# Attention's last head groups and the reload of the inputs, in a fused AdaLN, attention and expert-FFN kernel

## The chip, the cores and the metric

The kernel runs on one core of one Trainium2 chip. Its time is the device time of one execution in microseconds (us). Before the change, the median of three runs is 682.12 us, from 680.97 to 682.19.

## What is computed

Everything is float32, with batch 32, sequence 128 and width 128, and 16 heads of 8. Two recurrent scans of 128 steps stand around an attention with relative positions, and a mixture of 8 experts with 2 choices per row ends it:

```python
x = x + attn(cond(cond_1024, x))          # cond: h = tanh(h * leak + sigmoid(h Wh' + z_t Wz' + b) * z_t)
x = x + ffn(cond2(x, cond_1024))          # cond2: h = tanh(x_t Wx + b + h Wh)

# inside attn, per batch b and head h
scores = (q k' + q . rel_k[q - k]) / sqrt(8)
attn   = softmax(scores)
out    = attn v + attn . rel_v[q - k]     # w1 + w2
return out @ Wo.T + bo

# ffn: router softmax, top 2 of 8, gelu experts of width 512
```

The two terms of `out` matter here: w1 is called the value product, w2 the relative value product.

## The kernel before

The program has three blocks. All engines meet at the end of each block.

1. The first scan, with the projections and the relative scores hidden beside it (0 to about 217 us in the profile).
2. Attention (L496, about 217 to 421 us). A step S of 64 treats one half of the heads of one batch. TensorE makes content scores (L566), turns scores (L579), makes value products (L594) and relative value products (L603), and turns the values (L616). VectorE adds the scores and finds maxima (L673) and transposes (L693). GpSimd subtracts the maxima (L515) and accumulates into `TOT` (L524, L531, L535). ScalarE takes the exponentials (L731) and copies banks (L739, L751). `TOT` lies in the memory of `hs`, so the profile calls it hs. `OT` lies in `q_all`, `xT` and `k_all` share one memory, too.
3. The second scan (`column_products`, L420, with `ACT h L1128`), with routing beside it, and then the expert tiles (L1089, L1110). The second scan's 128 steps form a chain of matmul and tanh.

Four batches form a group of relative value products. The group's 128 matmuls run in four jobs (`relative_product`, 64 instruction records per job), each into one bank. ScalarE copies each bank into `w2e` (`copy_relative`, L739). VectorE transposes blocks of 32 x 32 of one batch's share of `w2e` into `w2q` (`turn_relative`, L693), GpSimd multiplies it by the reciprocal of the softmax's sum (L531) and adds it to `TOT` (L535). One such share is a piece n, of 32 in all. Piece n adds to the lower half of the first index of `TOT` where n is even, and to the upper half where n is odd. For the groups before the last one all this lies between other steps. For the last group it stands alone, behind the last step:

```python
for n in range(GB * (NG - 1), GB * NG):     # GpSimd: pieces 28 to 31
    add_relative(n, B)
```

TensorE then waits for all pieces (`s_acc2` at 32), turns the totals with 32 transposes over four banks (L656), which ScalarE (L758) and VectorE (L719) copy into `OT` by turns, and makes the first inputs of the second scan from `OT` and `wf`.

SyncE issues the loads: one load of relative scores per step into a ring of four (`s2t`, L158), the keys of a group (L150), and, behind the last step's load, the whole of the transposed inputs into `xT` (2 MB, L508), which overwrites the keys. At the head of the third block it loads `packed` (the router's weights and small tables, L931) and the residual rows `x1r` (2 MB, L932). Semaphores named in the code order all engines. No scheduler takes part: the order of the code is the order on each engine.

## Time and profile before

| | us |
|---|---|
| median of the runs | 682.12 |
| lowest, highest | 680.97, 682.19 |
| the profiled execution, first to last instruction | 714.4 |
| TensorE busy | 592.5 (83%) |
| VectorE busy | 435.9 (61%) |
| GpSimd busy | 404.6 (57%) |
| ScalarE busy | 392.0 (55%) |
| granted TensorE clock, mean | 0.912 |

The profiled execution is 32.3 us longer than the median of the runs. The profile gives no time of it beyond the span. Engines are called PE (TensorE), PEld (its weight loads), DVE (VectorE), ACT (ScalarE), POOL (GpSimd) and SP (SyncE). "x" counts instruction records; "idle before <-R" says how long the engine stood still and what released it; "issue" is a wait for nothing that the profile shows. A granted clock of 1.00 is TensorE's higher level (2.4 GHz), 0.50 its lower one (1.2 GHz).

### The profile page before, as it was taken

How to read it: one execution, taken by the hardware profiler on the slowest of the kernel's cores; microseconds unless marked ns; L12 is line 12 of the kernel's file. 1: busy time of each engine (PE TensorE's matmuls, PEld its weight loads, DVE VectorE, ACT ScalarE, POOL GpSimd, SP SyncE). 2: the span in 40 equal slices, each digit the busy share in tenths (PEclk: the TensorE clock that was granted, in tenths of full speed). 3: DMA queues.
4: the chain of work that ended last, by engine and by line, in shares of the span. 5: the costliest groups of instructions: out<-in, count | busy, mean ns of one | idle time of the engine just before them, and what ended most of it. 6: DMA issues, size and time to landing. Idle time of an engine off the chain costs nothing. (4 is left out here: it accounts for less than half of the span.)

```text
span 714.4 us, 27247 instructions
## 1 busy us (share of the span) xinstructions
PE 592.5 (83%) x10479; PEld 449.8 (63%) x10479; DVE 435.9 (61%) x2041; ACT 392.0 (55%) x1112; POOL 404.6 (57%) x459
## 2 busy tenths in 40 slices
PE   2888888888779999999998767777767987799993
PEld 1556555555567776776766643433335977799992
DVE  1666666666557777777866325455565744355777
ACT  4666666666414555555554423222325866689883
POOL 4444555544428888898877421444443677656552
PEclk9999999999989999999999978555556999999997
DMA  7355656554596776667666033332111223222653
GB/s 256 120 208 210 225 194 224 214 207 180 222 275 181 215 205 182 192 199 197 190 174 210 4 137 106 112 122 68 36 52 38 58 81 85 71 63 73 217 176 111
DMA packets 111946, 108.73 MB, mean 152 GB/s; under 512 B 7136, under 2 KB 85472, under 8 KB 111440
## 3 DMA queue, kind: packets, MB, share of 16 engines
q1 hardware_dynamic: 107120, 97.66, 42.9%
q0 software_dynamic: 4320, 8.89, 3.7%
q8 instruction: 80, 1.31, 0.9%
q10 hardware_dynamic: 384, 0.52, 0.2%
q14 instruction: 42, 0.34, 0.2%
HBM read 59.43 MB, written 45.52 MB: 147 GB/s over the span
## 5 line engine op out<-in xcount | busy, mean ns | idle before, releaser
L515 POOL TENSOR_TENSOR sc<-sc,mx 128x1024 f32<-128x1024 f32 x64 | 121.0, 1897 | 46.8 <-DVE mx L673 46.8
L406 POOL TENSOR_SCALAR QD<-q_all,mask 128x128 f32<-128x128 f32 x126 | 88.5, 714 | 98.5 <-DVE pre L361 95.2
L673 DVE CUSTOM_DVE_ANT_0 sc<-banks,s2t 128x128 f32<-128x128 f32 x512 | 112.0, 286 | 43.5 <-PE banks L566 42.1
L1213 POOL DMA_INDIRECT expert_outputs<-yr,xr x71 | 75.5, 1063 | 60.6 <-issue 33.3
L1198 POOL DMA_INDIRECT expert_inputs<-rows,slotu x64 | 64.0, 1000 | 70.1 <-ACT h L1128 64.7
L731 ACT ACTIVATE PT<-banks 128x512 f32<-128x512 f32 x128 | 69.6, 596 | 60.5 <-PE banks L579 60.5
L1146 ACT ACTIVATE hid<-banks,w1b 128x128 f32<-128x128 f32 x284 | 80.7, 367 | 23.3 <-PE banks L1089 18.0
L352 DVE COPY s2stage<-banks 128x512 f32<-128x512 f32 (+1 forms) x90 | 76.6, 852 | 16.6 <-PE banks L253 16.6
L1128 ACT ACTIVATE h<-banks,bias 128x32 f32<-128x32 f32 x128 | 36.8, 287 | 87.3 <-PE banks L420 78.8
L253 PE MATMUL banks<-RK,QD 32*128 32x128 f32 x1024 | 78.5, 454 | 3.9 <-DVE s2stage L352 0.9
L1110 PE MATMUL banks<-w2b,hid 128*128 128x128 f32 x568 | 76.9, 279 | 5.7 <-ACT hid L1146 5.4
L1089 PE MATMUL banks<-xt,w1b 128*128 128x128 f32 x568 | 76.1, 278 | 0.2 <-DVE xt L1437 0.2
L1110 PEld LDWEIGHTS banks<-w2b,hid 128*128 128x128 f32 x568 | 69.9, 194 | 7.6 <-ACT hid L1146 6.5
L579 PEld LDWEIGHTS banks<-ident,sc 128*128 128x128 f32 x512 | 55.7, 142 | 27.6 <-issue 14.2
L420 PEld LDWEIGHTS banks<-h,wh 128*32 128x32 f32 x1016 | 24.9, 134 | 73.5 <-ACT h L1128 64.3
L420 PE MATMUL banks<-h,wh 128*32 128x32 f32 x1016 | 41.0, 241 | 36.2 <-ACT h L1128 32.8
L579 PE MATMUL banks<-ident,sc 128*128 128x128 f32 x512 | 70.4, 281 | 0.1
L219 PEld LDWEIGHTS banks<-hs,wh 128*32 128x32 f32 x1016 | 25.6, 140 | 71.1 <-ACT hs L312 71.1
L361 DVE TENSOR_TENSOR_SCAN pre<-xz,gl 128x64 f32<-128x64 f32 x128 | 37.4, 292 | 53.9 <-ACT gl L309 53.9
L1089 PEld LDWEIGHTS banks<-xt,w1b 128*128 128x128 f32 x568 | 69.7, 193 | 0.7 <-DVE xt L1437 0.6
L253 PEld LDWEIGHTS banks<-RK,QD 32*128 32x128 f32 x1024 | 61.1, 318 | 9.8 <-issue 7.8
L219 PE MATMUL banks<-hs,wh 128*32 128x32 f32 x1016 | 42.6, 251 | 28.8 <-ACT hs L312 25.4
(145 smaller groups left out, 1065.5 us busy)
## 6 DMA issues: line engine op xcount, KB each, us to landing
s_scratch<-s2stage SPq DMA_DIRECT2D x32, 1024.0 KB, 4.8
s2t<-s_scratch SPq DMA_DIRECT2D x64, 512.0 KB, 4.8
xr<-expert_inputs SPq DMA_DIRECT2D x71, 64.5 KB
xz<-in_xz SPq DMA_DIRECT2D x8, 512.0 KB, 5.8
yb<-expert_outputs SPq DMA_DIRECT2D x16, 256.0 KB
w2all<-in_w2b SPq DMA_DIRECT2D x8, 320.0 KB
w1a<-in_w1b SPq DMA_DIRECT2D x8, 258.0 KB
k_all<-in_xT SPq DMA_DIRECT2D x1, 2048.0 KB, 10.4
```

Of the source, the lines that this page charges most:

```text
L219: mm = pe.matmul(ps[bank][at, lo:hi], w[:, at], moving, start=first, stop=last, tile_position=(0, 32 * c), skip_group_check=True)
L253: mm = pe.matmul(ps[4 + j][:, tl * T:(tl + 1) * T], QD[G % 3][32 * j:32 * j + 32, tl].rearrange("p h b -> p (h b)"), relk_window(j, t), st ...
L352: dve.tensor_copy(stage[G % SETS][:, lo:hi].rearrange("p g q k -> p (g q k)"), banks[:, (4 + lo) * BANK:(4 + hi) * BANK]).then_inc(s_s2c, 1)
L406: op = pool.tensor_scalar(QD[G % 3][:, :, h, :], q_all[:, :, quad(G)].rearrange("p b t -> p t b"), mask[:, h:h + 1], None, ALU.mult)
L515: pool.tensor_tensor(sc[U % RING][:], sc[U % RING][:], mx[U % RING][:].unsqueeze(2).broadcast_to([P, HH, T]), ALU.subtract)\
L579: mm = pe.transpose(blocked[:, j // 2, j % 2], sc[U % RING][:, 4 * x + j, :], ident[:])
L673: op = dve.tensor_tensor_reduce(out=sc[r][:, h, :], in0=ps[2 * (U % 2) + h // 4][:, h % 4 * T:(h % 4 + 1) * T], in1=s2t[r][:, h, :], scale ...
L731: act.activation(pairs[:, 2 * (2 * u + x):2 * (2 * u + x) + 2], ps[4 + x][:].rearrange("p (a r) -> p a r", a=2), ACT.Exp, scale=DH ** -0.5 ...
L1089: mm = pe.matmul(ps[2 + k % 2][:, f * P:(f + 1) * P], w1b[k % 2][:, f * P:(f + 1) * P], xt[k % 2][:], start=True, stop=True)
L1110: mm = pe.matmul(ps[4 + k % 2][:, 0:D], hid[k % 2][:, f, :], w2b[k % 2][:, f * D:(f + 1) * D], start=(f == 0), stop=(f == FC - 1))
L1146: op = act.activation(hid[k % 2][:, f, :], ps[2 + k % 2][:, f * P:(f + 1) * P], ACT.Gelu, bias=w1b[k % 2][:, FF + f:FF + f + 1])
L1213: pool.indirect_dma_start(yg_dram, bass.IndirectOffsetOnAxis(xr[k][:, D:].bitcast(U32), 0), yr[k][:], None).then_inc(s_ys[k], 16)
```

## The change

- **Transposes from the banks.** ScalarE's last four copies into `w2e` are gone. VectorE transposes the last four pieces out of the four banks, with a stride of 64 elements. Each has its own target (`last_turned`: both `w2q` and two of the `sc` tiles).
- **Shared pieces, in another order.** `LAST` is 28, 30, 29, 31. GpSimd normalises and adds the first three, VectorE the fourth.
- **Totals in halves.** TensorE waits for pieces 28 and 30 before the first 16 transposes and for 29 and 31 before the other 16. They go over eight banks (`TOT_BANKS`), and only the last one waits for a copy. The matmuls of the first inputs no longer wait for ScalarE's copies.
- **Reload in pieces.** Two pieces of 256 KB of `xT` go behind the score loads 58 and 60. The other 1.5 MB goes at the head of the third block, ahead of `x1r`; the second scan waits for it at its step 22. `packed` moves into the memory of the key blocks and is loaded at the end of attention.
- The even chunks of the second scan use bank 4 in place of bank 0, and `positions` the other way round.

```diff
+            XT_AT = (NU - 6, NU - 4)
+            LAST = (B - 4, B - 2, B - 3, B - 1)
+            TOT_BANKS = (5, 6, 7, 0, 1, 2, 3, 5)
...
+            last_turned = [w2q[0], w2q[1]] + [sc[i][:].rearrange("p h k -> p (h k)")[:, 0:H * 32]
+                                              .rearrange("p (h r) -> p h r", r=32) for i in range(2)]
...
                         if U % UG == UG // 2 and 0 < U // UG < NG - 1:
                             sp.wait_ge(s_s1, UG * (U // UG))
                             load_keys(sp, U // UG + 1)
-                    for i in range(2):
-                        sp.wait_ge(s_kb[i], NG // 2 * 16 * QUAD)
-                    sp.dma_start(xT[:], a["xT"]).then_inc(s_xb, 16)
-                    sp.wait_ge(s_xb, 16)
+                        if U in XT_AT:
+                            m = XT_AT.index(U)
+                            for i in range(2):
+                                sp.wait_ge(s_kb[i], NG // 2 * 16 * QUAD)
+                            sp.dma_start(xT[:, m * TC:(m + 1) * TC, :], a["xT"][:, m * TC:(m + 1) * TC, :]).then_inc(s_xb, 16)
+                    sp.wait_ge(s_s1, NU)
+                    sp.dma_start(packed, a["packed"]).then_inc(s_rin, 16)
...
-                    for n in range(GB * (NG - 1), GB * NG):
-                        add_relative(n, B)
+                    for i in range(GB - 1):
+                        add_relative(B - GB + i, B, LAST[i], last_turned[i])
...
-                    pe.wait_ge(s_e2, JOBS)
-                    pe.wait_ge(s_xb, 16)
+                    pe.wait_ge(s_exp, 2 * NU)
+                    pe.wait_ge(s_xb, 16 * len(XT_AT))
                     inputs_of_scan2(pe, 0, wx2, xT, 0, TC, True)
                     pe.wait_ge(s_acc1, B)
-                    pe.wait_ge(s_acc2, B)
+                    pe.wait_ge(s_acc2, B - 2)
+                    pe.wait_ge(s_e6, w1_copied(B - 1))
+                    pe.wait_ge(s_wn, B)
                     for c in range(NG):
-                        if c >= 4:
-                            pe.wait_ge(s_otd if c % 2 else s_ot, c // 2 - 1)
-                        turned = ps[4 + c % 4][:].rearrange("p (t b) -> p b t", b=GB)
+                        if c == 3:
+                            pe.wait_ge(s_w2t, B)
+                        if c == NG // 2:
+                            pe.wait_ge(s_acc2, B - 1)
+                            pe.wait_ge(s_accd, 1)
+                        if c == NG - 1:
+                            pe.wait_ge(s_ot, 1)
+                        turned = ps[TOT_BANKS[c]][:].rearrange("p (t b) -> p b t", b=GB)
...
-                    dve.wait_ge(s_e2, JOBS)
-                    for n in range(GB * (NG - 1), GB * NG):
-                        turn_relative(n)
+                    dve.wait_ge(s_w2, JOBS * NG)
+                    products = banks[:, 0:JOBS * BANK].rearrange("p (q n) -> p n q", n=GBH)
+                    for i in range(GB):
+                        if i < 2:
+                            dve.wait_ge(s_acc2, B - GB - 1 + i)
+                        n = LAST[i]
+                        dve.transpose(last_turned[i][:], products[:, n % GB * H:(n % GB + 1) * H, :]).then_inc(s_w2t, 1)
+                    n = LAST[-1]
+                    held = last_turned[-1][:, :, 0:DH]
+                    dve.wait_ge(s_w2t, B)
+                    dve.tensor_tensor(held, held, rec[:, n * H:(n + 1) * H].unsqueeze(2).broadcast_to([P, H, DH]), ALU.mult)\
+                        .then_inc(s_lastn, 1)
...
+                    to = TOT[:, n % 2 * H:(n % 2 + 1) * H, n // 2, :]
+                    dve.tensor_tensor(to, to, held, ALU.add).then_inc(s_accd, 1)
...
-                    for k in range(JOBS):
-                        copy_relative(NG - 1, k, k, s_e2)
...
-                sp.dma_start(packed[:], a["packed"]).then_inc(s_rin, 16)
+                sp.dma_start(xT[:, XT0:, :], a["xT"][:, XT0:, :]).then_inc(s_xc, 16)
                 sp.dma_start(x1r[:], a["xrow"]).then_inc(s_xrow, 16)
...
+                            if m == 1 and j == 6:
+                                pe.wait_ge(s_xc, 16)
```

VectorE at attention's end, before the change; L693 is `turn_relative`, L719 the copy of the turned totals:

```order
L687 TENSOR_TENSOR wn<-banks,rec 128x128 [waits value_products_added,reciprocals_ready]
L693 STREAM_TRANSPOSE w2q<-w2e 128x512 [waits relative_value_products_added,last_relative_products_copied]
L693 STREAM_TRANSPOSE w2q<-w2e 128x512 [waits relative_value_products_added] x3
L719 COPY q_all<-banks 128x128x4 [waits attention_outputs_turned] x4
L496 UNCONDITIONAL_BRANCH
```

VectorE at the same place, after the change:

```order
L717 TENSOR_TENSOR wn<-banks,rec 128x128 [waits value_products_added,reciprocals_ready]
L750 STREAM_TRANSPOSE w2q<-banks 128x512 [waits relative_value_products_added,relative_value_products_ready]
L750 STREAM_TRANSPOSE w2q<-banks 128x512 [waits relative_value_products_added]
L750 STREAM_TRANSPOSE sc<-banks 128x512 x2
L754 TENSOR_TENSOR sc<-sc,rec 128x16x8 [waits relative_value_products_turned]
L759 TENSOR_TENSOR hs<-hs,sc 128x16x8 [waits value_products_added,last_relative_products_normalised]
L762 COPY q_all<-banks 128x128x4 [waits attention_outputs_turned] x4
L512 UNCONDITIONAL_BRANCH
```

The wait for ScalarE's copies is gone, the last two transposes wait for nothing of GpSimd, and two instructions for the fourth piece stand ahead of the copies.

TensorE's transposes of the totals, before (L656) and after (L686):

```order
L656 MATMUL banks<-ident,hs 128x128 [waits relative_value_products_added,value_products_added]
L656 MATMUL banks<-ident,hs 128x128 x15
L656 MATMUL banks<-ident,hs 128x128 [waits attention_outputs_copied]
L656 MATMUL banks<-ident,hs 128x128 x3
L656 MATMUL banks<-ident,hs 128x128 [waits attention_outputs_copied_by_vector]
```

```order
L686 MATMUL banks<-ident,hs 128x128 [waits product_bank_copied,value_products_normalised,relative_value_products_added,value_products_added]
L686 MATMUL banks<-ident,hs 128x128 x11
L686 MATMUL banks<-ident,hs 128x128 [waits relative_value_products_turned]
L686 MATMUL banks<-ident,hs 128x128 x3
L686 MATMUL banks<-ident,hs 128x128 [waits last_relative_products_added,relative_value_products_added]
L686 MATMUL banks<-ident,hs 128x128 x11
L686 MATMUL banks<-ident,hs 128x128 [waits attention_outputs_copied]
```

The one wait for all totals became two, and four waits for copies became one.

SyncE's queue from the last loads of attention to the head of the third block, before and after; in_xT is the input that `xT` (k_all) is loaded from:

```order
L158 DMA s2t<-s_scratch 128x8x128 [waits scores_summed_and_maxima_ready] x11
L508 DMA k_all<-in_xT 128x4096 [waits key_blocks_loaded1,key_blocks_loaded0]
L496 UNCONDITIONAL_BRANCH [waits inputs_loaded_again]
L929 UNCONDITIONAL_BRANCH [waits barrier_Pool_Activation_PE_DVE_SP_release]
L931 DMA packed<-in_packed 128x697
L932 DMA x1r<-in_xrow 128x4096
```

```order
L159 DMA s2t<-s_scratch 128x8x128 [waits scores_summed_and_maxima_ready] x6
L526 DMA k_all<-in_xT 128x512 [waits key_blocks_loaded1,key_blocks_loaded0]
L159 DMA s2t<-s_scratch 128x8x128 [waits scores_summed_and_maxima_ready] x2
L526 DMA k_all<-in_xT 128x512 [waits key_blocks_loaded1,key_blocks_loaded0]
L159 DMA s2t<-s_scratch 128x8x128 [waits scores_summed_and_maxima_ready] x3
L528 DMA kb_home<-in_packed 128x697 [waits content_scores_ready]
L512 UNCONDITIONAL_BRANCH [waits router_inputs_loaded,inputs_loaded_again]
L965 UNCONDITIONAL_BRANCH [waits barrier_Pool_Activation_PE_DVE_SP_release]
L967 DMA k_all<-in_xT 128x3072
L968 DMA x1r<-in_xrow 128x4096
```

One transfer of 2 MB became two of 256 KB inside attention and one of 1.5 MB ahead of `x1r`, and `packed` moved ahead of the meeting of the engines.

## Rows read from the trace of the kernel before

**Rows 1.** Busy time of each engine by stretch, with clock and DMA share.

```profile
core 0: us, PE busy (x) PEld busy (x) DVE busy (x) ACT busy (x) POOL busy (x), PEclk, DMA share, GB/s
...
409.25:421.30 12.05, 7.48 (x48) 5.46 (x48) 5.47 (x8) 2.39 (x4) 3.29 (x8) 0.86 0.00 0
```

**Rows 2.** TensorE's timeline at attention's end: start, us, work, idle before it.

```profile
388.08 0.51 PE L603 MATMUL banks<-PT,relv 128*8 128x64 f32 x19 [2.98 <-issue]
...
404.09 2.02 PE L603 MATMUL banks<-PT,relv 128*8 128x64 f32 x128 [0.81 <-issue]
407.54 1.02 PE L603 MATMUL banks<-PT,relv 128*8 128x64 f32 x57 [1.44 <-issue]
409.25 1.07 PE L420 MATMUL banks<-k_all,wx 128*32 128x512 f32 x8 [0.69 <-ACT w2e L739]
413.77 5.35 PE L656 MATMUL banks<-ident,hs 128*128 128x128 f32 x32 [3.46 <-POOL hs L535]
419.91 1.06 PE L420 MATMUL banks<-q_all,wf 128*32 128x512 f32 x8 [0.78 <-DVE q_all L719]
```

**Rows 3.** ScalarE's timeline, attention's end and the second scan's first steps.

```profile
401.59 0.60 ACT L751 ACTIVATE w1e<-banks 128x512 f32<-128x512 f32 x1 [1.30 <-PE banks L594]
...
408.60 0.60 ACT L739 ACTIVATE w2e<-banks 128x512 f32<-128x512 f32 x1 [1.94 <-PE banks L603]
...
424.44 0.29 ACT L1128 ACTIVATE h<-banks,bias 128x32 f32<-128x32 f32 x1 [0.44 <-PE banks L420]
425.19 0.29 ACT L1128 ACTIVATE h<-banks,bias 128x32 f32<-128x32 f32 x1 [0.45 <-PE banks L420]
426.23 0.29 ACT L1128 ACTIVATE h<-banks,bias 128x32 f32<-128x32 f32 x1 [0.75 <-PE banks L420]
```

**Rows 4.** VectorE's timeline at attention's end.

```profile
409.23 1.30 DVE L693 STREAM_TRANSPOSE w2q<-w2e 128x512 f32<-128x512 f32 x2 [5.56 <-ACT w2e L739]
...
419.16 0.69 DVE L719 COPY q_all<-banks 128x512 f32<-128x512 f32 x1 [0.18 <-PE banks L656]
```

**Rows 5.** GpSimd's timeline at attention's end: first and last of eight instructions.

```profile
410.02 0.41 POOL L531 TENSOR_TENSOR w2q<-w2q,rec 128x128 f32<-128x128 f32 x1 [5.82 <-DVE w2q L693]
...
413.18 0.45 POOL L535 TENSOR_TENSOR hs<-hs,w2q 128x128 f32<-128x128 f32 x1
```

**Rows 6.** VectorE's groups by form: count, busy us, mean ns of one, idle before.

```profile
L1437 DVE COPY xt<-banks 128x128 f32<-128x128 f32 x71 | 19.9, 281 | 4.4 <-PE banks L1082 2.9 <-issue 1.3
...
L343 DVE TENSOR_SCALAR q_all<-banks,cols 128x128 f32<-128x128 f32 x32 | 13.5, 422 | 0.0
...
L687 DVE TENSOR_TENSOR wn<-banks,rec 128x128 f32<-128x128 f32 x32 | 9.3, 292 | 1.1
```

**Rows 7.** Busy time by stretch around TensorE's changes of clock (columns of rows 1).

```profile
410.45:413.87 3.42, 0.10 (x1) 0.13 (x2) 1.51 (x3) 0.00 (x0) 2.88 (x7) 1.00 0.00 0
413.87:417.29 3.42, 3.42 (x17) 3.42 (x18) 0.69 (x1) 1.19 (x2) 0.00 (x0) 0.50 0.00 0
...
420.70:424.11 3.41, 1.84 (x56) 0.81 (x56) 0.00 (x0) 1.15 (x4) 0.00 (x0) 1.00 0.55 176
```

**Rows 8.** DMA queues, 376.0 to 385.5 us: packets, MB; then an issue's us to landing.

```profile
q1 hardware_dynamic: 2993, 2.82, 87.5%
...
k_all<-in_xT SPq DMA_DIRECT2D x1, 2048.0 KB, 10.4
```

**Rows 9.** DMA queues, 385.5 to 388.1 us.

```profile
q1 hardware_dynamic: 58, 0.72, 66.5%
q8 instruction: 1, 0.02, 2.9%
```

**Rows 10.** DMA queues, 395.5 to 401.3 us, nothing moves.

```profile
DMA packets 0, 0.00 MB, mean 0 GB/s; under 512 B 0, under 2 KB 0, under 8 KB 0
```

**Rows 11.** DMA queues and landings, 422.0 to 431.0 us, the second scan's head.

```profile
q8 instruction: 2, 0.03, 2.2%
...
x1r<-in_xrow SPq DMA_DIRECT2D x1, 2048.0 KB, 9.4
```

More of the change, by code:

```diff
@@ L76, in sba @@
             return att.enter_context(nc.sbuf_tensor(name, shape, dt))
-        KB = [sba(f"KB{i}", [P, QUAD, QUAD, T]) for i in range(2)]
+        kb_home = sb("kb_home", [P, 2, QUAD * QUAD * T])
+        KB = [kb_home[:, i].rearrange("p (h b t) -> p h b t", h=QUAD, b=QUAD) for i in range(2)]
         HH = H // 2
@@ L394, in _ @@
                 for i in range(2):
-                    pool.memset(KB[i][:], 0.0).then_inc(s_kz, 1)
+                    pool.memset(kb_home[:, i], 0.0).then_inc(s_kz, 1)
                 pool.wait_ge(s_att_in, 16 * 4)
@@ L424, in inputs_of_scan2 @@
         def inputs_of_scan2(pe, m, w, columns, lo, n, first):
-            return column_products(pe, m % 2, lo * B, (lo + n) * B, w,
+            return column_products(pe, SB[m % 2], lo * B, (lo + n) * B, w,
                                    columns[:, m * TC + lo:m * TC + lo + n, :], first and lo == 0, False)
+        SEG = NCH * E
+        widths = {"rwT": E, "upper": P, "iota": E, "ebase": E, "marks": E * MT, "hops": 2 * SEG, "turns": 2,
+                  "padid": E + NULL, "destf": 2 * JT, "bo": D}
+        packed = kb_home[:].rearrange("p i x -> p (i x)")[:, 0:sum(widths.values())]
+        s_rin = sem("router_inputs_loaded")
+        s_xc = sem("later_inputs_loaded_again")
+        XT0 = 2 * TC
+        SB = (4, 1)
         with ExitStack() as st4:
@@ L476, in build @@
             s_otd = sem("attention_outputs_copied_by_vector")
+            s_lastn = sem("last_relative_products_normalised")
+            s_accd = sem("last_relative_products_added")
             s_in = sem("first_inputs_of_scan2_ready")
@@ L505, in _ @@
                             load_keys(sp, U // UG + 1)
-                    for i in range(2):
-                        sp.wait_ge(s_kb[i], NG // 2 * 16 * QUAD)
-                    sp.dma_start(xT[:], a["xT"]).then_inc(s_xb, 16)
-                    sp.wait_ge(s_xb, 16)
+                        if U in XT_AT:
[5 more added lines that the diff above has]
+                    sp.dma_start(packed, a["packed"]).then_inc(s_rin, 16)
+                    sp.wait_ge(s_xb, 16 * len(XT_AT))
+                    sp.wait_ge(s_rin, 16)
                 @block.gpsimd
@@ L524, in add_value, with add_relative @@
                         pool.tensor_tensor(TOT[:, b], TOT[:, b], wn[b % 2][:], ALU.add).then_inc(s_acc1, 1)
-                    def add_relative(n, values):
+                    def add_relative(p, values, n=None, held=None):
+                        n = p if n is None else n
+                        held = w2q[p % 2] if held is None else held
                         to = TOT[:, n % 2 * H:(n % 2 + 1) * H, n // 2, :]
-                        turned = w2q[n % 2][:, :, 0:DH]
-                        pool.wait_ge(s_w2t, n + 1)
+                        turned = held[:, :, 0:DH]
+                        pool.wait_ge(s_w2t, p + 1)
                         pool.wait_ge(s_rec, n + 1)
@@ L532, in add_relative @@
                                            .broadcast_to([P, H, DH]), ALU.mult).then_inc(s_w2n, 1)
-                        pool.wait_ge(s_w2n, n + 1)
+                        pool.wait_ge(s_w2n, p + 1)
                         pool.wait_ge(s_acc1, values)
-                        pool.tensor_tensor(to, to, w2q[n % 2][:, :, 0:DH], ALU.add).then_inc(s_acc2, 1)
+                        pool.tensor_tensor(to, to, turned, ALU.add).then_inc(s_acc2, 1)
                     def clear(i):
@@ L770, in build @@
         w2all = sb("w2all", [P, E, FC * D + D])
-        widths = {"rwT": E, "upper": P, "iota": E, "ebase": E, "marks": E * MT, "hops": 2 * SEG, "turns": 2,
-                  "padid": E + NULL, "destf": 2 * JT, "bo": D}
-        packed = sb("packed", [P, sum(widths.values())])
         rwT, upper, iota, ebase, marks, hops, turns, padid, destf, bo_bc = (
@@ L1008, in step @@
                             pe.wait_ge(s_h2, t + 1)
-                            column_products(pe, r, j * B, (j + 1) * B, wh2, before(m, j), False, True).then_inc(s_r, 1)
+                            column_products(pe, SB[r], j * B, (j + 1) * B, wh2, before(m, j), False, True).then_inc(s_r, 1)
+                            if m == 1 and j == 6:
+                                pe.wait_ge(s_xc, 16)
                             if 6 <= j < 10 and m + 1 < NCH:
@@ L1050, in step @@
                         if j == 7 and scan_on:
-                            positions(c, 4, 0)
+                            positions(c, 0, 0)
                         if j == 15 and scan_on and c == CA:
@@ L1395, in step @@
                     for part in range(3):
-                        slots(c, 4, 0, part)
+                        slots(c, 0, 0, part)
                     if c == CA:
```

11 lines of the change are left out of this document (5 added, 6 removed).

## The prediction

> **What bounds the kernel now.** I read the busy time by stretch first. From 409.25 to 421.30 us, the end of attention, TensorE is busy for 7.48 of 12.05 us and no other engine for more than 5.47, with the DMA silent [rows 1]. So this stretch is a chain that passes from engine to engine, and the timelines show it. The last relative value product ends at 408.56 (407.54 + 1.02) [rows 2]. ScalarE copies it from 408.60 to 409.20 [rows 3]. VectorE transposes from 409.23 [rows 4]. GpSimd works without a pause from 410.02 to 413.63 on eight instructions, four pieces of 0.90 us each (3.61 / 4) [rows 5]. TensorE starts 0.14 us behind it, at 413.77, and turns the totals in 5.35 us [rows 2]. The last copy runs from 419.16 to 419.85 [rows 4], and the matmuls that need it start at 419.91 [rows 2]. From the last product's end to them it is 11.35 us.
>
> Ahead of this, TensorE is the engine that others wait for, and it stands still on "issue": 2.98 us until 388.08, 0.81 until 404.09 and 1.44 until 407.54 [rows 2]. Behind it, the second scan is a chain of short steps of about 0.75 us [rows 3]. Work removed from either chain therefore shortens the kernel, since everything in the third block starts from the end of attention.
>
> **Part 1, the end of attention.** I walk the chain again from 408.56.
> - VectorE needs no copy by ScalarE, so its first transpose starts at about 408.60 in place of 409.23. The first piece follows a transpose's start by 0.79 us (410.02 − 409.23) [rows 4, 5], so GpSimd starts at 409.39.
> - TensorE's first half needs two pieces: 409.39 + 2 x 0.90 + 0.14 = 411.33, against 413.77. This gains 2.44 us: 0.63 from the copy and 1.81 from the two pieces no longer waited for.
> - The other half needs GpSimd's third piece, at 409.39 + 2.70 = 412.09, and VectorE's. Four transposes pitched 0.59 (two in 1.30, one in 0.71) end by 411.1, and a multiply and an add of about 0.29 each [rows 6] end by 411.8. Both come while TensorE still turns the first half (16 transposes, see below, last until 412.9 or later), so they cost nothing. This is the cover of VectorE's two new instructions. Were it gone, GpSimd's fourth piece would be waited for as before.
> - The transposes take 5.35 us where the first 3.4 run at half the clock, behind 3.46 us in which TensorE stood idle [rows 2, 7]. Now it idles only from 409.64 (the first inputs move up to 408.57 and take 1.07) to 411.33, which is 1.69 us. No row shows whether the clock falls behind so short a pause. At the half clock 17 of them took 3.42 us, 0.20 each, and the 25 records of the following stretch took 2.63, 0.11 each [rows 7]. So 32 cost between 5.35 (the clock falls) and 32 x 0.11 = 3.5 us (it does not). A row speaks for each: a pause of 3.46 us brought the fall at 413.87, but one stretch with 1.84 us of work in 3.41 also stood ahead of the fall at 424.11 [rows 7]. I take the middle, a gain of 0.9 us, and keep 0 and 1.85.
> - Behind the last transpose stand a copy and the matmuls, 0.79 us as before (419.91 − 419.12). The waits for copies that are gone were no bound, as the transposes ran without a gap.
>
> VectorE's transpose out of a bank with a stride has no row. From below, it costs what the one from `w2e` costs, 0.71. From above, a strided access with 128 elements costs 422 ns where a plain one costs 281 [rows 6]; with 512 elements this adds 4 x 0.14 = 0.56 us to each. The four would then be pitched 1.15, the first piece would come 0.56 later, the second would wait for the second transpose, and the start of TensorE would slip by about 0.9 us in all. I take no addition, because ScalarE's copy in this very order (L739) took 0.60 us, no more than its plain copy of a bank (L751) [rows 3]. So part 1 gains 2.44 + 0.9 = 3.3 us, with 1.5 and 4.3 as ends.
>
> **Part 2, the reload.** The pause of 2.98 us lies in the middle of 64 records of one job, where nothing in the code waits. While it lasts, one packet of queue "q8 instruction" moves [rows 9], and in the 9.5 us ahead of it none, while the load of 2 MB, 10.4 us long, and the score loads fill the DMA [rows 8]. So TensorE waited for its instructions, and the reload may have held them up. In the changed kernel only 0.5 MB of the inputs is moved in attention, behind the score loads 58 and 60 and not behind the last. If the reload was the cause, all of 2.98 us goes. But a long time without instruction packets also occurs when nothing else moves: none from 395.5 to 401.3 us [rows 10], and the pauses of 0.81 and 1.44 us fall in that quiet time. In a dense run of matmuls, then, a pause of 0.8 to 1.4 us may stand here as well. I take half of 2.98, which is 1.5 us, with 0 and 3.0 as ends. What TensorE gets back here is kept, since the rows left out of [rows 2] up to 402 us show no wait of TensorE for another engine above 0.4 us.
>
> The Trainium skill, page "DMA: Bandwidth & Descriptors", section "Queues, rings and completion order", says that a DMA engine goes round its queues packet by packet and drains a whole packet, of some 9 to 17 descriptors, before it switches. By this rule the fetch stood behind the reload's long descriptors, and part 2 would be the whole 3.0 us and the sum 6.6 in place of 5.1; the quiet stretch of [rows 10] speaks against this as the only cause.
>
> **Part 3, the head of the second scan.** The step from 425.19 to 426.23 took 1.04 us and its neighbour 0.75 [rows 3], as TensorE waited there for `packed`. With `packed` loaded earlier, 0.3 us goes. The load of `packed` itself (348 KB) comes behind the last content scores, in a time when the DMA is soon at rest [rows 10]. The 1.5 MB of `xT` is needed at step 22, some 16 us in. At the rate of `x1r` (2 MB in 9.4 us [rows 11]) it takes 7 us, so it is hidden, with 9 us to spare. `x1r` itself lands at about 16.5 us (3.5 MB at that rate), and is first used in the second chunk of 16 steps, behind the routing of the first, hidden too. The score loads 59 to 63 queue behind 256 KB each time on SyncE, about 1.2 us, against a ring of four. The order of banks costs nothing. The clock may fall and rise at other places in the scan; a step costs 0.75 us at half the clock and some 0.07 less at the full one, so 14 steps at another level are ±1.0 us, which I put in the range alone.
>
> **Sum.** 3.3 + 1.5 + 0.3 = 5.1 us of the profiled 714.4, giving 709.3. The median of the runs is 32.3 us shorter than the profiled execution. If everything shrinks alike, 5.1 become 4.9, and I make no difference: 682.12 − 5.1 = 677.0 us.
>
> **Rivals.**
> 1. The reload was not the cause, and the pause in TensorE's job stays or moves. For it: [rows 10]. Against it: no pause so long stands elsewhere in the attention's end. Gain 3.6 us: 678.5. Chance 0.22.
> 2. The transposes from the banks take 1.27 us each. Gain 5.1 − 0.9: 677.9. For it: VectorE's strided access in [rows 6]. Against it: ScalarE's in [rows 3]. Chance 0.08.
> 3. Pauses like the one at 388 come at the head of the second scan, where 3.5 MB now move at once for about 16 us in place of 2.3 MB. TensorE takes its instructions 16 KB a packet (0.02 MB in [rows 9]), some two to three packets in that time. For it: the pause of [rows 2] fell beside the reload. Against it: two instruction packets came beside `x1r` before [rows 11] and the scan's steps there stayed at 0.75 [rows 3]. The mechanism presupposes that bulk loads hold fetches up, so part 2 then pays in full and the gain ahead of the scan is 3.3 + 3.0 + 0.3 = 6.6 us. One pause of 3 us leaves 678.5; two leave 681.5, about no change (chance 0.07); from 6.6 us of pauses in all the change loses, and three of 3.0, which is 9.0, make it 2.4 us slower: 684.5. Chance 0.06. The same rule of the Trainium skill, "DMA: Bandwidth & Descriptors", section "Queues, rings and completion order", would bring this about, since the new load's descriptors are nearly as long as the old one's; [rows 11] does not bear it out.
> 4. The change does not do what it says: TensorE's first half starts early but the second half waits for a late third or fourth piece. It would have to come after 412.9, 0.8 us later than worked out. A delay of 1 us costs 0.2 to 1.0: 677.6. Chance 0.04.
>
> **How the numbers follow.** The forecast, 677.0 us, has 0.53. Rivals 1, 2 and 4 are faster as well. About 0.2% is what a measurement of this kernel can tell from no change, here 1.4 us. Faster: 0.53 + 0.22 + 0.08 + 0.04 = 0.87. Same: 0.07. Slower: 0.06. The range takes the ends of the parts: 4.3 + 3.0 + 0.3 = 7.6 with some clock gained is 8.1, 674.0; at the other end 1.5 + 0 + 0.3 less up to 0.3 of clock lost is 1.5, 680.6. Outside lie rival 3 and the far tails, 0.17 or so.
>
> **What would show each step.** Right: VectorE's first transpose starts within 0.1 us of the last product's end and takes about 0.7; TensorE's first transpose of totals starts about 2.8 us behind that end (5.21 before), without a gap at the 17th; the matmuls from `OT` start 7.1 to 9.0 us behind it (11.35 before); no pause of 3 us in the jobs at the last steps; the sixth tanh step of the scan as long as its neighbours; no "issue" pause in TensorE in the scan's first 16 us. Wrong: transposes of 1.2 us; a gap between the halves; a pause of 1 us or more in the relative products where the 2.98 stood; long steps at the scan's head beside the new load; or a clock share in the second scan that differs by more than 14 steps.

## The result, and the profile of the changed kernel

| | before | after |
|---|---|---|
| median of the runs, us | 682.15 (680.97 to 685.9) | 672.88 (671.49 to 674.52) |
| ratio, 95% interval | | 0.9845 (0.9809 to 0.988) |
| profiled span, us | 714.4 | 671.5 |

The change saves 9.3 us (682.15 − 672.88), about twice the 5.1 forecast, and the time lies 1.1 us below the range. The profiled execution of the kernel before was an unusually slow one: its second scan took 122.3 us where every other profile has 88 to 91, so for that part I compare with a later profile of the same kernel, called b0_before below, whose own run, at 687.64 us, was the longest of its twelve (677.33 to 687.64).

The end of attention first, in TensorE's timeline of the kernel after (start, us, work, idle before it):

```profile
391.33 1.10 PE L626 MATMUL banks<-PT,relv 128*8 128x64 f32 x64
392.36 1.09 PE L602 MATMUL banks<-ident,sc 128*128 128x128 f32 x8
...
403.93 2.05 PE L626 MATMUL banks<-PT,relv 128*8 128x64 f32 x128 [0.38 <-issue]
407.66 1.03 PE L626 MATMUL banks<-PT,relv 128*8 128x64 f32 x57 [1.68 <-issue]
408.47 1.07 PE L421 MATMUL banks<-k_all,wx 128*32 128x512 f32 x8
411.45 3.69 PE L686 MATMUL banks<-ident,hs 128*128 128x128 f32 x32 [1.90 <-issue]
415.92 1.06 PE L421 MATMUL banks<-q_all,wf 128*32 128x512 f32 x8 [0.78 <-DVE q_all L762]
```

They answer to [rows 2]. The last relative value product ends at 408.69. The first transpose of the totals starts 2.76 us behind it (5.21 before), the 32 are one unbroken group of 3.69 us (5.35 before), and the matmuls from `OT` start 7.23 us behind (11.35 before). The job where the kernel before stood still for 2.98 us, the first row here, has no pause. The pause ahead of 407.66 is still there, 1.68 us against 1.44.

The part of attention ahead of its end did not get shorter as a whole, though. From the first content score to the last relative value product it took 203.4 us before and 203.3 after. The last two groups of content scores, before (L566) and after (L589), show why:

```profile
378.73 1.14 PE L566 MATMUL banks<-KB,q_all 32*128 32x512 f32 x8
388.52 1.14 PE L566 MATMUL banks<-KB,q_all 32*128 32x512 f32 x8
```

```profile
382.25 1.14 PE L589 MATMUL banks<-kb_home,q_all 32*128 32x512 f32 x8
388.80 1.14 PE L589 MATMUL banks<-kb_home,q_all 32*128 32x512 f32 x8
```

Between the two, 9.79 us became 6.55, mainly by the 2.98 us of the pause. But the first of them stands 173.6 us behind the first content score (205.13) before, and 176.9 us behind it (205.38) after. So the 3.2 us won here had been lost ahead of it, among others in a pause of 1.58 us at 254.05 that the profile before does not have.

VectorE's timeline of the kernel after, which answers to [rows 4]:

```profile
408.73 1.31 DVE L750 STREAM_TRANSPOSE w2q<-banks 128x512 f32<-128x512 f32 x2 [4.78 <-PE banks L626]
409.96 1.27 DVE L750 STREAM_TRANSPOSE sc<-banks 128x512 f32<-128x512 f32 x2
411.27 0.29 DVE L754 TENSOR_TENSOR sc<-sc,rec 128x128 f32<-128x128 f32 x1
411.60 0.38 DVE L759 TENSOR_TENSOR hs<-hs,sc 128x128 f32<-128x128 f32 x1
```

GpSimd's (the first, second and sixth of its instructions), which answers to [rows 5]:

```profile
409.52 0.40 POOL L554 TENSOR_TENSOR w2q<-w2q,rec 128x128 f32<-128x128 f32 x1 [5.04 <-DVE w2q L750]
410.00 0.45 POOL L558 TENSOR_TENSOR hs<-hs,w2q 128x128 f32<-128x128 f32 x1
...
411.90 0.46 POOL L558 TENSOR_TENSOR hs<-hs,sc 128x128 f32<-128x128 f32 x1
```

VectorE starts 0.04 us behind the last product, and a pair of transposes out of the banks takes 1.31 and 1.27 us, as out of `w2e` (1.30 in [rows 4]): the stride costs nothing. VectorE's piece is done at 411.98 and GpSimd's third at 412.36. Both lie ahead of the 17th transpose of the totals (411.45 plus half of 3.69 is 413.3).

Busy time by stretch (columns as in [rows 1]; PEclk is the granted clock), kernel after:

```profile
core 0: us, PE busy (x) PEld busy (x) DVE busy (x) ACT busy (x) POOL busy (x), PEclk, DMA share, GB/s
409.30:418.70 9.40, 5.97 (x76) 4.07 (x72) 5.37 (x10) 2.97 (x6) 4.01 (x8) 1.00 0.11 19
420.00:430.00 10.00, 7.59 (x227) 3.99 (x227) 0.00 (x0) 4.04 (x15) 0.00 (x0) 0.83 0.99 370
```

The clock stays at its full level, 1.00 (2.4 GHz), through the end of attention, where it was 0.86 on average in [rows 1]. At the head of the second scan the DMA is full (0.99). Its queues and landings from 417 to 433 us, beside [rows 11], and TensorE's one pause there:

```profile
q8 instruction: 3, 0.05, 1.7%
...
x1r<-in_xrow SPq DMA_DIRECT2D x1, 2048.0 KB, 13.3
k_all<-in_xT SPq DMA_DIRECT2D x1, 1536.0 KB, 7.1
```

```profile
430.50 0.31 PE L421 MATMUL banks<-wo,q_all 128*32 128x128 f32 x3 [0.83 <-issue]
```

The rest of `xT` lands after 7.1 us, as worked out, and `x1r` after 13.3 in place of 9.4. One pause of 0.83 us comes 12.8 us into the scan and lengthens one step to 1.59 us (0.68 otherwise).

### The profile page after: what moved, and what is told of

Its sections match the earlier page's. It is cut to its first block and busy times, and to the rows that moved or that the text cites. A ratio compares the mean times of both kernels' runs of the same rounds, so it can differ in the third digit from the quotient of the medians.

```text
span 671.5 us, 27247 instructions
## 1 busy us (share of the span) xinstructions
PE 570.6 (85%) x10479; PEld 437.1 (65%) x10479; DVE 436.7 (65%) x2043; ACT 391.1 (58%) x1108; POOL 402.3 (60%) x457
## 3 DMA queue, kind: packets, MB, share of 16 engines
q8 instruction: 80, 1.31, 0.9%
## 5 line engine op out<-in xcount | busy, mean ns | idle before, releaser
L1148 PE MATMUL banks<-w2b,hid 128*128 128x128 f32 x568 | 75.5, 276 | 0.6 <-ACT hid L1184 0.6
L313 ACT ACTIVATE hs<-pre 128x32 f32<-128x32 f32 x128 | 29.6, 231 | 47.0 <-DVE pre L362 47.0
L1481 DVE TENSOR_SCALAR w2b<-w2all 128x640 f32 x71 | 35.3, 497 | 32.0 <-issue 30.2
## 6 DMA issues: line engine op xcount, KB each, us to landing
x1r<-in_xrow SPq DMA_DIRECT2D x1, 2048.0 KB, 13.3
```

The costliest lines, as they stand in the source:

```text
L1148: mm = pe.matmul(ps[4 + k % 2][:, 0:D], hid[k % 2][:, f, :], w2b[k % 2][:, f * D:(f + 1) * D], start=(f == 0), stop=(f == FC - 1))
```

## The experiments

The theory: the end of attention and the reload bring independent gains that add up (A). The rival: only one of them matters and the rest is the clock or scatter (B). Each ratio is to runs of the kernel before that alternated with it on the same chip. Single runs scatter by ±0.5 to 0.8%, so the short stages of a profile say more about a mechanism than a median does. The long ones, the body above all, scatter by several microseconds themselves. "Body" is attention from the first content score to the last relative value product, "tail" from there to the matmuls from `OT`, "scan" the second scan from the first tanh to the last, "pause" TensorE's pause on "issue" in one job of relative or plain value products, which comes 183 to 188 us into the body wherever the reload stands in its old place.

| run | median us | ratio (95%) | body | tail | scan | pause |
|---|---|---|---|---|---|---|
| after, first set | 672.88 | 0.9845 (0.9809 to 0.988) | 203.3 | 7.23 | 88.2 | none |
| b0_before | 683.27 | 0.9989 (0.996 to 1.0018) | 209.9 | 11.35 | 90.9 | 2.99 |
| a0_after | 674.84 | 0.9863 (0.9822 to 0.9904) | 207.5 | 7.23 | 87.9 | 0.34 |
| e1_tail | 677.93 | 0.9918 (0.9886 to 0.9949) | 204.2 | 7.23 | 89.8 | 2.56 |
| e2_reload | 678.6 | 0.9942 (0.9917 to 0.9966) | 204.0 | 12.60 | 88.0 | none |
| e3_packed | 682.28 | 0.9994 (0.9967 to 1.0021) | 206.8 | 11.35 | 88.3 | 3.66 |
| e4_no_halves | 677.22 | 0.9909 (0.9875 to 0.9943) | 205.5 | 8.24 | 90.6 | none |
| e5_gpsimd_all | 674.5 | 0.988 (0.9836 to 0.9924) | 204.8 | 7.27 | 88.5 | none |
| e6_same_bytes | 681.15 | 0.9981 (0.995 to 1.0012) | 205.4 | 11.34 | 89.3 | 2.44 |
| e7_two_halves | 674.11 | 0.9866 (0.9829 to 0.9904) | 203.6 | 7.23 | 87.8 | 0.54, 0.48 |
| e8_pieces_late | 674.71 | 0.986 (0.9826 to 0.9894) | 205.6 | 7.23 | 89.2 | 1.07 |
| e9_whole_early | 679.56 | 0.9944 (0.9919 to 0.9969) | 205.9 | 12.24 | 88.3 | 1.09 |
| e10_weights_apart | 673.26 | 0.9833 (0.9796 to 0.9869) | 206.3 | 7.23 | 87.7 | 0.34 |

### The two kernels again

The kernels as they are, for the scatter and for a normal profile of the kernel before.

> The kernel before, once more, for a second profile of it. In the first one the second scan took 122.3 us from the first to the last tanh, with every second step at 1.26 us beside GpSimd's scatters; in the profile of the changed kernel it took 88.2 us with steps of 0.68 us beside the same scatters. Theory A (what the second scan's steps take differs from execution to execution and is not the change's): the scan here takes 88 to 95 us and the span is near 680 us, with attention's end still 11.3 us long from the last relative value product to the matmuls from the turned totals. Theory B (the change itself made the scan faster): the scan is again near 120 us and the time still 682.

> The changed kernel, once more, beside the others. Both theories: 9 to 10.5 us below the kernel before, as measured. Attention's end 7.2 us, the second scan 88 us. If the two profiles (this and the second one of the kernel before) differ by 9 to 10 us, the stretches of the two tell where each microsecond lies.

The scan and the tail came as expected in both; the span of b0_before came 5 us longer than expected. The bodies show the scatter: 209.9 us here and 203.4 in the first profile of the same kernel, 207.5 in a0_after and 203.3 in the profile of after. TensorE's pause in b0_before, and its wait for `packed` in the scan:

```profile
393.17 0.52 PE L603 MATMUL banks<-PT,relv 128*8 128x64 f32 x19 [2.99 <-issue]
...
432.81 0.29 PE L420 MATMUL banks<-packed,h 128*32 128x8 f32 x8 [1.03 <-DMA packed<-in_packed]
```

ScalarE's timeline shows the step that holds this wait:

```profile
431.85 0.29 ACT L1128 ACTIVATE h<-banks,bias 128x32 f32<-128x32 f32 x1 [0.46 <-PE banks L420]
433.32 0.29 ACT L1128 ACTIVATE h<-banks,bias 128x32 f32<-128x32 f32 x1 [1.19 <-PE banks L420]
```

The step takes 1.47 us, against 1.04 in [rows 3]. The wait is thus a matter of chance, and not always there (see e1_tail).

### One part alone

e1_tail has the new end of attention and the old reload (after, less this):

```diff
-                        if U in XT_AT:
-                            m = XT_AT.index(U)
-                            for i in range(2):
-                                sp.wait_ge(s_kb[i], NG // 2 * 16 * QUAD)
-                            sp.dma_start(xT[:, m * TC:(m + 1) * TC, :], a["xT"][:, m * TC:(m + 1) * TC, :]).then_inc(s_xb, 16)
-                    sp.wait_ge(s_s1, NU)
-                    sp.dma_start(packed, a["packed"]).then_inc(s_rin, 16)
...
+                    for i in range(2):
+                        sp.wait_ge(s_kb[i], NG // 2 * 16 * QUAD)
+                    sp.dma_start(xT[:], a["xT"]).then_inc(s_xb, 16)
...
-                sp.dma_start(xT[:, XT0:, :], a["xT"][:, XT0:, :]).then_inc(s_xc, 16)
+                sp.dma_start(packed, a["packed"]).then_inc(s_rin, 16)
```

> The changed end of attention alone (transposes from the banks, shared pieces, halves, the banks' new order); the inputs are reloaded whole as before and the router's inputs at the head of the last block. Theory A (the chain): attention's end went from 11.35 to 7.2 us in the profiles, so this gains 4.1 us: 678.0. The rest of the 9.3 is the reload's. Theory B (the reload is worth nothing, and the rest comes by the clock or the state of the scan behind the shorter end): 672.9 to 674.

e2_reload is the counterpart: the new reload and the early `packed`, and the old end.

> The changed reload alone (two pieces of the inputs in attention, the rest ahead of the residual rows, the router's inputs in the key blocks' memory); the end of attention as before. Theory A: it has what the end lacks, 4.5 to 5.5 us: 677.2, of which up to 3 us from TensorE's pauses for instructions in attention, 0.3 from the wait for the router's inputs. Theory B: nothing but the 0.3: 681.8.

e1_tail gains 0.82% and e2_reload 0.58%. The sum, 1.40%, is what both together gain in the same set (1.37%). A holds: the parts add up, 5.6 us (3.5 to 7.8) and 4.0 us (2.3 to 5.7). Of the 5.6 the tail in the profiles explains 4.1; where the rest lies is not shown. In e1_tail the tail is 7.23 us and the pause 2.56. The long sixth step is not there: all its neighbours take 0.74 too. In e2_reload the pause is gone, and its tail shows how the old end can fare, in TensorE's timeline:

```profile
409.77 1.72 PE L421 MATMUL banks<-k_all,wx 128*32 128x512 f32 x8 [0.69 <-ACT w2e L754]
414.30 6.60 PE L671 MATMUL banks<-ident,hs 128*128 128x128 f32 x32 [2.81 <-POOL hs L550]
```

and the stretch of both by busy time and granted clock:

```profile
409.50:421.60 12.10, 8.32 (x40) 6.55 (x40) 5.46 (x8) 2.61 (x5) 3.30 (x8) 0.58 0.00 0
```

Here the clock was low already when the first inputs began (1.72 us for what took 1.07), and it is 0.58 over the stretch: nearly all of the 32 transposes ran at its lower level (1.2 GHz), 6.60 us. The old end cost 11.35 us in four profiles, 12.60 here and 12.24 in e9_whole_early. The new one costs 7.23 or 7.27 wherever its waits are as in the change (seven profiles), even in e8_pieces_late, where the first inputs took 2.01 us at a granted clock of 0.57: it was back at 1.00 for the 32 transposes, 3.68 us.

### `packed` alone

e3_packed is the kernel before with this:

```diff
+                    sp.wait_ge(s_s1, NU)
+                    sp.dma_start(packed, a["packed"]).then_inc(s_rin, 16)
                     sp.wait_ge(s_xb, 16)
...
-                sp.dma_start(packed[:], a["packed"]).then_inc(s_rin, 16)
```

> The kernel before, with `packed` alone loaded early (behind the last content scores) into the home of `KB`; `xT` is still reloaded whole in attention and the tail is the old one. Asks where the 2 to 3 us of the second scan come from that the new reload gained (span of the tanh steps 88.0 against 89.8 and 90.9). Theory `the wait for packed`: only the long sixth step goes (1.47 to about 0.7), the scan takes 90.1 of 90.9, the pause of 3 us in attention stays (2.8 to 3.2), and the run is 0.8 us (0.1%) faster than before: ratio 0.9985 to 0.9992. Theory `what the loads do to the instruction packets at the scan's head`: the whole scan takes 88 to 88.5, ratio 0.995 to 0.997.

```profile
390.52 0.81 PE L613 MATMUL banks<-PT,relv 128*8 128x64 f32 x19 [3.66 <-issue]
```

The median does not move (0.9994) and the pause is the longest of all. The scan took 88.3 us, which speaks for the second theory, but e9_whole_early, with `packed` at its old place, has 88.3 too, and e4_no_halves, with the new reload, 90.6. One scan tells nothing to a microsecond. Six scans with the loads of their first 16 us as in the change (after, a0, e2, e4, e5, e8) have a mean of 88.7 and a spread of 2.7; four with `packed` at its old place (b0, e1, e6, e9) have 89.6 and 2.6. A gain of about 0.8 us is possible, and not settled.

### The parts of the new end

e4_no_halves makes TensorE wait for all pieces first:

```diff
-                    pe.wait_ge(s_acc2, B - 2)
+                    pe.wait_ge(s_acc2, B - 1)
+                    pe.wait_ge(s_accd, 1)
+                    pe.wait_ge(s_w2t, B)
...
-                        if c == NG // 2:
-                            pe.wait_ge(s_acc2, B - 1)
-                            pe.wait_ge(s_accd, 1)
```

> The kernel after, but TensorE waits for all last pieces ahead of the first transposes of totals. Theory A (the halves hide the third piece and VectorE's): GpSimd's third piece ends 3.7 us behind the last product, so the transposes start at 3.8 in place of 2.76, and the matmuls from OT at 8.3 in place of 7.23 if the clock holds, at up to 9.9 if the longer pause (1.9 to 2.9 us) lets it fall. The run is 1.0 to 2.7 us longer than the kernel after: ratio to before 0.988 to 0.990. Theory B (the order of waits does not matter, the transposes are bound by their copies): no difference from the kernel after, ratio 0.986.

```profile
414.85 3.68 PE L683 MATMUL banks<-ident,hs 128*128 128x128 f32 x32 [2.91 <-POOL hs L558]
419.31 1.06 PE L421 MATMUL banks<-q_all,wf 128*32 128x512 f32 x8 [0.78 <-DVE q_all L759]
```

The transposes start 3.77 us behind the last product and the matmuls from `OT` 8.24 us behind it, 1.01 more than in the kernel after: A to the tenth, with the clock held although TensorE was idle for 2.91 us. So the halves are worth 1.0 us. The median is 2.7 us above that of e5_gpsimd_all of the same set; this is more than the tail explains, and its scan was the long one (90.6).

e5_gpsimd_all gives GpSimd the fourth piece too and takes VectorE's multiply and add out:

```diff
-                    for i in range(GB - 1):
+                    for i in range(GB):
...
-                            pe.wait_ge(s_acc2, B - 1)
-                            pe.wait_ge(s_accd, 1)
+                            pe.wait_ge(s_acc2, B)
...
```

> The kernel after, but GpSimd does all four last pieces (VectorE multiplies and adds none). Theory A: the fourth piece ends 0.9 us behind the third, 4.6 us behind the last product, which is about when the first 16 transposes are done (2.76 + 1.85 = 4.6), so VectorE's share of the work is worth 0 to 0.2 us and the ratio is that of the kernel after, 0.986. Theory B (the second half is late even in the kernel after, so each tenth counts): a gap of 0.9 us at the 17th transpose, ratio 0.9875.

```profile
412.50 3.73 PE L685 MATMUL banks<-ident,hs 128*128 128x128 f32 x32 [1.90 <-issue]
417.01 1.06 PE L421 MATMUL banks<-q_all,wf 128*32 128x512 f32 x8 [0.78 <-DVE q_all L752]
```

The transposes take 3.73 in place of 3.69 us and nothing else moves: sharing the pieces is worth 0.04 us once the totals are turned in halves. A holds.

### Why the reload held TensorE up

e6_same_bytes leaves the reload of 2 MB where it was, and cuts each partition's 16 KB into eight of 2 KB:

```diff
-                    sp.dma_start(xT[:], a["xT"]).then_inc(s_xb, 16)
+                    for m in range(NCH):
+                        sp.dma_start(xT[:, m * TC:(m + 1) * TC, :], a["xT"][:, m * TC:(m + 1) * TC, :]).then_inc(s_xb, 16)
```

> The kernel before, with one change: the reload of `xT` in attention is issued at the same place and with all its 2 MB, but as eight loads of 256 KB, so each partition's descriptor is 2 KB long in place of 16 KB. Asks why the reload held TensorE's instructions up for 3 us. Theory `long packets` (a DMA engine finishes a queue's whole packet before it turns to the next queue): with short descriptors the pause of 3.0 us shrinks to below 1, and the run gains 2 to 3 us, ratio 0.9955 to 0.997. Theory `bytes ahead` (what counts is that 2 MB more are under way): the pause stays at 2.8 to 3.2 and the ratio is 0.999 to 1.001.

```profile
387.96 0.51 PE L604 MATMUL banks<-PT,relv 128*8 128x64 f32 x19 [2.44 <-issue]
```

The pause is 2.44 us, just below the 2.56 to 3.66 of the others and far from the "below 1" of `long packets`. Long descriptors are not what makes most of it. `bytes ahead` is nearer, though it gave 2.8 to 3.2. The ratio (0.995 to 1.0012) decides nothing.

e8_pieces_late puts only 0.5 MB in the old place:

```diff
-                        if U in XT_AT:
-                            m = XT_AT.index(U)
-                            for i in range(2):
+                    for i in range(2):
...
+                    for m in range(2):
```

> The kernel after, with its two pieces of 256 KB issued where the kernel before had the whole reload, behind the last score load. Theory `bytes at once`: 0.5 MB is too little to hold a fetch up, pause of 0.3 to 1.0 us, ratio 0.986. Theory `place`: the pause of 2.6 to 3.9 us returns, ratio 0.990 to 0.991.

e9_whole_early is the kernel before with its whole reload behind score load 58 (`if U == NU - 6:`, inside the loop):

> The kernel before, with its whole reload (2 MB, one load) moved up to stand behind score load 58 in place of behind the last one. Theory `bytes at once`: the pause moves up by about 20 us with the load and keeps its 2.6 to 3.9 us, ratio 0.999 to 1.001; the score load behind it waits up to 8 us, which the ring of four should cover. Theory `place`: the pause goes, ratio 0.995 to 0.997.

e7_two_halves moves all of `xT` in two loads of 1 MB at the places of the pieces (`T // 2` for `TC`), and none later:

> The kernel after, but all of `xT` is reloaded in attention, in two halves of 1 MB at the places of its two pieces (behind score loads 58 and 60); the second scan's head loads no `xT`. Theory `bytes at once` (a fetch of TensorE's instructions suffers from a large load under way, wherever it stands): TensorE pauses for 1 to 3 us once or twice beside the halves and the kernel is 1.5 to 3 us slower than the kernel after, ratio 0.989 to 0.991. Theory `place` (only a load behind the last score load hurts): no pause above 0.6 us between 165 and 195 us of attention, ratio 0.986.

TensorE's pauses in e8_pieces_late, e9_whole_early and e7_two_halves, in this order:

```profile
388.69 0.52 PE L625 MATMUL banks<-PT,relv 128*8 128x64 f32 x19 [1.07 <-issue]
```

```profile
379.55 0.89 PE L595 MATMUL banks<-PT,V 128*9 128x128 f32 x23 [1.09 <-issue]
```

```profile
376.05 0.86 PE L617 MATMUL banks<-PT,V 128*9 128x128 f32 x23 [0.54 <-issue]
388.38 0.51 PE L626 MATMUL banks<-PT,relv 128*8 128x64 f32 x19 [0.48 <-issue]
```

Neither theory holds alone. In the old place 2 MB cost 2.44 to 3.66 us (five profiles) and 0.5 MB 1.07. In the early place 2 MB cost 1.09, two times 1 MB 0.54 and 0.48, and two times 256 KB 0.34 or less. So bytes and place seem both to count, each for about a factor of two to three, but each of the variants has one profile alone. In e9_whole_early the pause moved with the load, into another job. It ends 8.2 us behind the load's issue (371.37), against 8.9 in the kernel before (379.18). The ratio of e9_whole_early shows that the place alone brings 0.56% (3.8 us, 2.1 to 5.5), most of what the whole new reload brought (0.58%), and more than the pause shrank by in its profile (1.9 us, 2.99 − 1.09). The two kernels with nothing changed but the amount or the place of the pieces, e7_two_halves and e8_pieces_late, cannot be told from the kernel after.

The DMA queues show what TensorE waited for. The queue "q8 instruction" moves packets of 16 KB, and a window of the profile counts a packet where it begins. The packet of the long pause in the kernel before (window 385.6 to 385.7 us) and in b0_before (390.5 to 390.6), that of the pause of 0.34 us in a0_after (389.0 to 389.1), and that of the pause of 1.44 us of [rows 2] (405.0 to 405.2):

```profile
q8 instruction: 1, 0.02, 74.9%
```

```profile
q8 instruction: 1, 0.02, 69.4%
```

```profile
q8 instruction: 1, 0.02, 65.9%
```

```profile
q8 instruction: 1, 0.02, 31.3%
```

The share is one of 16 engines' time, so these packets took 1.20, 1.11, 1.05 and 1.00 us. TensorE went on 1.2 to 1.5 us behind the end of each, at 388.08, 393.17, 391.47 and 407.54. The same is so of all 93 pauses on "issue" of 0.3 us or more in the bodies of the fourteen profiles: each ends 1.20 to 1.67 us behind the end of such a packet. So they are all of one kind, waits for a packet of instructions, with a load beside them or without. What differs is when the packet begins. In a0_after it began 2.1 us ahead of the pause, and in the five profiles with 2 MB in the old place between 0.4 us ahead of it (e6_same_bytes) and 1.3 us behind its start (e3_packed). The load goes with a late packet. What holds it up between the load and the queue stays open. The loads' own packets went on beside it, in b0_before from 390.8 to 393.1 us:

```profile
q1 hardware_dynamic: 50, 0.61, 64.2%
```

### A variation of the weight loads

e10_weights_apart spreads the experts' weights:

```diff
-                    sp.wait_ge(s_h2, (e // 2 + 1) * TC + 1)
+                    sp.wait_ge(s_h2, TC + 1 + 10 * e)
```

> The kernel after, with the eight experts' weights loaded one by one, ten scan steps apart, in place of two at a time every sixteen. Asks whether the pauses of TensorE inside the second scan come from the bulk loads beside them, and is the one candidate that could beat the kernel after. Theory `loads hold fetches up`: the steps that exceed their neighbours (so far 1.0 to 4 us in all in a scan of 88.0 to 90.6) shrink to below 0.6 in all, the scan takes 87.0 to 87.6 us, and the kernel is 0.5 to 1.5 us faster than the kernel after, ratio 0.984 to 0.986. Theory `their timing is chance`: the same pauses at other steps, the scan 88 to 90, ratio 0.986 to 0.988.

The scan took 87.7 us, the shortest, and of its steps one alone has a pause of "issue" above 0.2 us, in TensorE's timeline:

```profile
450.83 0.23 PE L421 MATMUL banks<-h,wh 128*32 128x32 f32 x3 [0.62 <-issue]
```

The second chunk's long steps (1.59 in the profile of after, 0.98 and 0.90 in a0_after) are gone, and one step of 1.52 us in the third chunk stays, so neither theory fits whole. The median, 673.26, is 0.9 us under that of e7_two_halves in the same set, less than the interval of either. That it beats the kernel after is not shown.

## Why the prediction was wrong

**Part 1, first term: right.** TensorE's first transpose was forecast 2.44 us earlier and came 2.45 earlier (5.21 − 2.76). VectorE's start, its transposes (0.65 each against 0.71), the first two pieces of 0.90 and the cover of the third and the fourth are as worked out (the third took 1.06, which nothing waited for). Rival 2 (1.27 us a transpose) and rival 4 (a gap at the 17th) did not occur.

**Part 1, second term: mis-sized.** "I take the middle, a gain of 0.9 us" was a compromise between two outcomes of which one had to come; the clock does not fall, and the gain is 1.66 us (5.35 − 3.69), near the end of 1.85. e4_no_halves shows that even 2.91 us of idle time kept it up. The old end was also not always as good as its profile: 12.24 and 12.60 in two of six. So the tail gains 4.1 us against a forecast of 3.3, and 4.5 on the mean of the six profiles (11.7 − 7.2).

**Part 2: the step that failed.** "I take half of 2.98, which is 1.5 us". The long pause hung on the reload as a whole: it was 2.44 us or more in all five profiles with 2 MB in the old place, and 0.34 or less in all six with the change's own reload (after, a0, e2, e4, e5, e10). By its median e2_reload gains 4.0 us (2.3 to 5.7), where parts 2 and 3 had 1.8. What led to the half was a misreading of [rows 10]. The pauses of 0.81 and 1.44 us end at 404.09 and 407.54 and do not fall in the quiet time from 395.5 to 401.3, and each has its own instruction packet, begun at 401.4 and 405.1. They stayed without the reload (0.38 and 1.68 in the kernel after; 0.81 and 1.44 in e2_reload). They show that TensorE waits for instructions in dense runs of matmuls even beside silent queues, for up to 2 us, and they say nothing against the reload as what made one such wait 3 us long. Rival 1 is dead.

The Trainium skill, page "DMA: Bandwidth & Descriptors", section "Queues, rings and completion order", states that a DMA engine drains a whole packet of descriptors from one queue before it turns to the next. The prediction drew from it that the pause goes whole, and it did. As the reason, a drain of long descriptors is not borne out: with descriptors of 2 KB in place of 16 KB the pause was still 2.44 us.

**Part 3: about right.** Rid of the wait for `packed` the scan gains 0.8 us at most in a profile and nothing in others; 0.3 was forecast. Rival 3 came in small: one pause of 0.83 us in the kernel after, where one of 3 us would have been needed to cost 3. The loads that keep the DMA busy for 13 us at the scan's head cost far less than the one beside attention.

**The sum.** 4.1 (tail) + 3.0 (pause) + 0.3 = 7.4 us would have given 674.7, inside the range. That sum is not shown as a whole, since the two profiles' bodies differ by 0.1 us and not by 3.0. On the mean, the body took 205.9 us in the five profiles with 2 MB in the old place and 205.2 in the six with the change's reload. The pauses on "issue" elsewhere in it differ by several microseconds between two profiles of the same kernel, and with spreads of 6.5 and 4.2 us these eleven do not settle whether the reload shortens the body by 0.7 us or by 3. The runs' medians say 5.6 + 4.0 = 9.6 us for the two parts, against the 9.3 measured and the 3.3 and 1.8 forecast. Beyond the 7.4 of the stages, some 2 of the 9.3 stay open between the clock in the old tail (0.4), the second scan (up to 0.5 more than the 0.3) and chance. The first set's interval, 8.2 to 13.0 us, leaves 7.4 out; a0_after's, 6.6 to 12.2 around 9.4, holds it.

The range failed for a reason of its own: its low end, 8.1 us of gain, took each part's own best end but hardly anything for what the single profile could not show, the varying cost of the old tail and the wait for `packed`.

## What to carry to other kernels

Where an engine stands on "issue" in the middle of a job, look at when its packet of instructions began and at what bulk load is under way, and move it or cut it: moving it alone brought 3.8 us here (2.1 to 5.5), and the kernels with all of it early or a quarter of it late cannot be told from the kernel after. In a chain that hands pieces from engine to engine at the end of a stage, let the consumer start on the first half; then a third and a fourth piece, and who does them, cost nothing. If a profile shows a long pause next to its possible cause and short ones without it, they can be of one kind and the cause still make the long one long; so the short ones are no reason to halve it. And before a pause is booked as a gain, look at whether the whole stretch around it got shorter.

## What was not expected of the hardware

- Cutting a load's descriptors from 16 KB to 2 KB left a pause of TensorE as it was (2.44 us against 2.56 to 3.66); the same bytes issued earlier (166 us into the body, against 174 to 179) left 1.09.
- All 93 pauses on "issue" of 0.3 us or more in fourteen attention bodies end 1.20 to 1.67 us behind the end of a packet of "q8 instruction".
- A pause of 2.91 us in TensorE's work did not lower its clock, and one of 3.46 us at the same place did, while in e2_reload it had fallen ahead of a pause of 2.81.
- One and the same kernel's attention body took 203.4 and 209.9 us in two profiles, and 203.3 and 207.5 for the kernel after, with pauses on "issue" that change in size from one execution to the next. Two rows of TensorE's timeline show the pause at one and the same matmul, in b0_before and in a0_after; the first profile of the kernel before has none there:

```profile
253.65 1.14 PE L566 MATMUL banks<-KB,q_all 32*128 32x512 f32 x7 [1.02 <-issue]
```

```profile
254.76 1.18 PE L589 MATMUL banks<-kb_home,q_all 32*128 32x512 f32 x7 [1.84 <-issue]
```
